# All head pairs of batch 0 first, then batch 1, with batch 1's MLP and norms laid between the experts

### What does this kernel compute?

```python
# x: (2, 1024, 128) float32, 16 heads of 64
def attn_a(x):                     # _ln: layer norm with scale and offset
    q, k, v = (_ln(x, s, b) @ W + bias for each of q, k, v)
    scores = q k^T / sqrt(128) + mask          # mask: -999 on the last key of the first query
    h = (softmax(scores) v) @ Wo + bo + x
    return gelu_tanh(_ln(h) @ W1 + b1) @ W2 + b2 + h
def attn_b(x):
    return (softmax(q k^T / 8) v) @ W_O + b_O
def ffn(x):                        # 8 experts of 128 -> 512 -> 128, and a shared one
    top_w, top_i = top_k(x @ gate_w + gate_b, 2)
    combine = softmax(top_w) placed at top_i
    out = sum_e combine[:, e] * (gelu(x @ w1[e] + b1[e]) @ w2[e] + b2[e])
    return out + gelu(x @ ws1 + bs1) @ ws2 + bs2
x = x + attn_a(_layernorm(x))
x = x + ffn(_layernorm(x))
x = x + attn_b(_layernorm(x))
return x + ffn(_layernorm(x))
```

### Which lines change?

Attention takes the eight head pairs of batch 0 in iterations 0 to 7 and those of batch 1 in 8 to 15; the buffers still alternate by iteration. So batch 1's tokens (groups 2 and 3) are first needed by iteration 8: their first norm goes into the prologue, their transposes and splits into iteration 0. Iteration 0 also keeps its score pairs out of the ring banks. The norm behind attention works on batch 0 in iteration 14, and its transposes are in iteration 15. The expert stage is cut into two halves, batch 0 (nine experts, unrolled) and batch 1 (nine experts, partly a loop), each expert over two groups; batch 1's norms, MLP and transposes are hung between units of the first half, and the norm and transposes of batch 0 for the next attention between units of the second. Gates are worked out for each half. Expert weights 0 and 1 are loaded after iteration 5, and x's groups 2 and 3 after the first weights.

```diff
@@ Attention.pe (act, dve, sp likewise) @@
-                with e.Fori(0, 6) as j:
-                    self.pe_iteration(e, 2 * j + 1, j, 1)
-                    self.pe_iteration(e, 2 * j + 2, j + 1, 0)
-                self.pe_iteration(e, 13, 6, 1)
-                self.pe_iteration(e, 14, 7, 0, feed=False)
+                for b in range(B):
+                    with e.Fori(0, 2) as j:
+                        for k in (1, 2):
+                            self.pe_iteration(e, 8 * b + 2 * j + k, 2 * j + k, b, k % 2)
+                    if b == 0:
+                        for n in (5, 6, 7, 8):
+                            self.pe_iteration(e, n, n % PAIRS, n // PAIRS)
+                self.pe_iteration(e, 13, 5, 1)
+                self.pe_iteration(e, 14, 6, 1, feed=False)
                 self.pe_iteration(e, 15, 7, 1, last=True, feed=False)
                 self.pe_pv(e, 15, 1, STEPS - 1)
+
+            def place(self, n, p, b, k):
+                if isinstance(n, int):
+                    return (n + k) % PAIRS, (n + k) // PAIRS
+                return p + k, b
...
-                        self.turn.pe(e, 2)
-                        self.turn.pe(e, 3)
-                e.wait_ge(*self.turn.ready(1, self.turn.n - 1))
+                e.wait_ge(*self.turn.ready(1))
...
                     if first and s == 0:
-                        self.pe_step_pair(e, n, b, s, first)
-                        e.wait_ge(self.turn.f32, 4 * self.turn.n)
-                        e.wait_ge(*self.turn.ready(3, 0))
-                        self.pe_qk(e, 0, p + b, 1 - b, self.RING)
-                        e.wait_ge(*self.turn.ready(3, min(1, self.turn.n - 1)))
+                        self.pe_step_pair(e, n, q, s, first)
+                        e.wait_ge(self.v_ready, 1)
+                        self.turn.pe(e, 2)
+                        self.pe_qk(e, 0, p1, b1, self.RING)
                     if s == 0 and not last:
...
+            def in_ring(self, n, s):
+                return s in self.IN_RING and not at(n, 0)
...
+            def act_turn(self, e, s):
+                k = s - 1
+                if 0 <= k < 2 * self.turn.n:
+                    self.turn.act(e, 2 + k // self.turn.n, k % self.turn.n)
...
+            UNITS = 2 * NE
+            NK = 2 * UNITS
+            HIGH = NK - 2
+            LOOP = (2, 7)
+
+            def __init__(self, name, turn, ready, gate_bank):
+                self.turn, self.ready_x, self.gate_bank = turn, ready, gate_bank
+                self.beside = {}
...
+            def experts(self, e, half, expert):
+                if half == 0:
+                    for ex in range(NE):
+                        expert(e, half, ex)
+                    return
+                for ex in range(self.LOOP[0]):
+                    expert(e, half, ex)
+                with e.Fori(*self.LOOP) as ex:
+                    expert(e, half, ex)
+                for ex in range(self.LOOP[1], NE):
+                    expert(e, half, ex)
...
+            def pe(self, e):
+                self.pe_up(e, 0, 0, 0)
+                for half in range(2):
+                    self.experts(e, half, self.pe_expert)
+
+            def pe_expert(self, e, half, ex):
+                for c in range(2):
+                    if c == 0:
+                        self.pe_up(e, half, ex, 1)
+                    elif not at(ex, NE - 1):
+                        self.pe_up(e, half, ex + 1, 0)
+                    elif half == 0:
+                        self.pe_up(e, 1, 0, 0)
+                    self.pe_down(e, half, ex, c)
+                    self.hook(e, "pe", half, ex, c)
...
+        norm_m = Norm("m", xn, tmp_m, [attn_a.y_done(g) for g in range(NG)])
+        turn_m = Turn("m", norm_m, [(ln_sb[:, 3, 0:1], ln_sb[:, 3, 1:2], xT32, None)], [7, 7, 7, 6],
+                      free={0: (attn_a.mrow_ready, 2 * NIT)})
         mlp = Mlp(turn_m, attn_a)
         norm_f1 = Norm("f1", x, xn, [(mlp.x_ready, g + 1) for g in range(NG)])
-        turn_f1 = Turn("f1", norm_f1, [(1.0, 0.0, None, xs[0])], [5, 6, 5, 6],
-                       free={0: (attn_a.rec_ready, 8 * NIT), 1: (attn_a.y_added, 2 * NIT)})
-        moe1 = Moe("moe1", turn_f1)
+        turn_f1 = Turn("f1", norm_f1, [(1.0, 0.0, None, xs[0])], [7, 5, 7, 6],
+                       free={1: (attn_a.rec_ready, 8 * NIT)})
+        turn_m.free[2] = (turn_f1.f32, 1)
+        moe1 = Moe("moe1", turn_f1, {0: [(w_lo, 2 * NE), (mlp.x_ready, 2)], 1: [(turn_f1.f32, 2)]}, (6, 7))
+        turn_m.free[3] = (moe1.gate, Moe.G_LG)
...
+        attn_a.between["act", 4] = together(act_norm_a, act_for_v)
+        attn_a.between["act", 7] = act_norm2_a
+        attn_a.between["dve", 4] = together(dve_stats_a, dve_for_v, dve_norm_a)
+        attn_a.between["dve", 6] = dve_norm2_a
...
+        attn_a.beside["act", 15, 7] = together(act_turns(turn_m, (1,)), act_last_weights)
         attn_a.beside["dve", 15, 7] = dve_last_weights
-        attn_a.beside["dve", 15, 3] = mlp.dve_b2
-
-        def act_norm(e, attn, norm):
-            for g in range(2):
-                norm.act_root(e, g)
-
-        def dve_norm(e, attn, norm):
-            for g in range(2):
-                norm.dve_stats(e, g)
-            for g in range(2):
-                norm.dve_norm(e, g)
-
-        for attn, norm in ((attn_a, norm_m), (attn_b, norm_f2)):
-            attn.beside["act", 15, 6] = lambda e, attn=attn, norm=norm: act_norm(e, attn, norm)
-            attn.beside["dve", 15, 6] = lambda e, attn=attn, norm=norm: dve_norm(e, attn, norm)
+        attn_a.beside["dve", 15, 2] = mlp.dve_b2
+        attn_a.beside["dve", 15, 3] = each(mlp.dve_h, (0, 1))
+        for attn, norm, turn in ((attn_a, norm_m, turn_m), (attn_b, norm_f2, turn_f2)):
+            attn.beside["dve", 14, 6] = together(dve_stats(norm, (0, 1)), dve_norms(norm, (0, 1)))
+            attn.beside["act", 14, 6] = act_roots(norm, (0, 1))
+            attn.beside["pe", 15, 6] = pe_turns(turn, (0,))
+            attn.beside["pe", 15, 7] = pe_turns(turn, (1,))
+            attn.beside["act", 15, 6] = act_turns(turn, (0,))
+        attn_b.beside["act", 15, 7] = act_turns(turn_f2, (1,))
+        attn_b.beside["dve", 15, 6] = dve_turns(turn_f2, (0,))
+        attn_b.beside["dve", 15, 7] = dve_turns(turn_f2, (1,))
+
+        for moe in (moe1, moe2):
+            for half in range(2):
+                k = (0, 12)[half]
+                moe.beside["pe", 0, k] = lambda e, moe=moe, half=half: moe.pe_gate(e, half)
+                moe.beside["dve", 0, k] = lambda e, moe=moe, half=half: moe.dve_gate(e, half)
+                moe.beside["act", 0, k + 1] = lambda e, moe=moe, half=half: moe.act_gate(e, half)
+                moe.beside["dve", 0, k + 1] = lambda e, moe=moe, half=half: moe.dve_gate_weights(e, half)
+
+        moe1.beside["dve", 0, 2] = dve_stats(norm_m, (2, 3))
+        moe1.beside["act", 0, 2] = act_roots(norm_m, (2, 3))
+        moe1.beside["dve", 0, 3] = together(dve_norms(norm_m, (2, 3)), each(mlp.dve_h, (2, 3)))
+        moe1.beside["pe", 0, 4] = pe_turns(turn_m, (2, 3))
+        moe1.beside["act", 0, 4] = act_turns(turn_m, (2, 3))
+        moe1.beside["pe", 0, 5] = lambda e: mlp.pe_up(e, 2)
+        moe1.beside["act", 0, 5] = lambda e: mlp.act(e, 2)
+        moe1.beside["pe", 0, 6] = lambda e: mlp.pe_up(e, 3)
+        moe1.beside["act", 0, 6] = lambda e: mlp.act(e, 3)
+        moe1.beside["pe", 0, 7] = each(mlp.pe_down, (2, 3))
+        moe1.beside["dve", 0, 8] = together(each(mlp.dve_down, (2, 3)), dve_stats(norm_f1, (2, 3)))
+        moe1.beside["act", 0, 8] = act_roots(norm_f1, (2, 3))
+        moe1.beside["dve", 0, 9] = dve_norms(norm_f1, (2, 3))
+        moe1.beside["pe", 0, 10] = pe_turns(turn_f1, (2, 3))
+        moe1.beside["act", 0, 10] = act_turns(turn_f1, (2, 3))
+        moe1.beside["dve", 0, 11] = dve_turns(turn_f1, (2, 3))
+
+        moe1.beside["dve", 1, 0] = dve_stats(norm_b, (0, 1))
+        moe1.beside["act", 1, 0] = act_roots(norm_b, (0, 1))
+        moe1.beside["dve", 1, 1] = dve_norms(norm_b, (0, 1))
+        moe1.beside["pe", 1, 2] = pe_turns(turn_b, (0, 1))
+        moe1.beside["act", 1, 2] = act_turns(turn_b, (0, 1))
+        moe1.beside["dve", 1, 3] = dve_turns(turn_b, (0, 1))
+        moe1.beside["act", 1, 14] = attn_b.act_weights
+        moe1.beside["dve", 1, 14] = attn_b.dve_weights
+        moe1.beside["dve", 1, 16] = dve_stats(norm_b, (2,))
+
+        moe2.beside["dve", 0, 2] = dve_stats(norm_f2, (2, 3))
+        moe2.beside["act", 0, 2] = act_roots(norm_f2, (2, 3))
+        moe2.beside["dve", 0, 3] = dve_norms(norm_f2, (2, 3))
+        moe2.beside["pe", 0, 4] = pe_turns(turn_f2, (2, 3))
+        moe2.beside["act", 0, 4] = act_turns(turn_f2, (2, 3))
+        moe2.beside["dve", 0, 5] = dve_turns(turn_f2, (2, 3))
...
+            load_x(0)
+            load_x(1)
+            for dst, name in ((ident, "ident"), (ident16, "ident16"), (mfirst, "mfirst"), (iota, "iota"), (ln_sb, "ln_sb")):
```

(109 more changed lines are left out.)

729 lines of the change are left out of this document (320 added, 409 removed).

### Where does the old version spend its time?

One profiled execution on the slowest core, in us unless ns is written; L12 is line 12 of the kernel. 1 busy time (PEld: TensorE's weight loads), 2 busy tenths in 40 slices (PEclk: granted clock), 3 DMA queues, 4 the chain that ended last, 5 costly groups with the idle time before them and its releaser, 6 DMA issues.

```text
span 1945.0 us, 38375 instructions
## 1 busy us (share of the span) xinstructions
PE 1832.3 (94%) x12032; PEld 837.3 (43%) x12032; DVE 1434.0 (74%) x3215; ACT 1239.0 (64%) x2010; POOL 1093.9 (56%) x460
## 2 busy tenths in 40 slices
PE   3799999999999997799987999999999999979999
PEld 1233333333333333577753333333333333346776
DVE  7466666666766789899984676767667676589997
ACT  5667766666776765544576667667667766554545
POOL 0587777878777784000004887778788777820000
PEclk9899999999999998899998999999999999989999
DMA  4111121111112211000002111221111122000000
GB/s 141 33 33 34 32 57 41 32 32 32 32 32 49 71 38 56 19 1 0 0 13 54 33 33 32 44 54 32 32 32 32 32 51 47 1 1 2 0 0 22
DMA packets 36357, 64.04 MB, mean 33 GB/s; under 512 B 6072, under 2 KB 17720, under 8 KB 36290
## 3 DMA queue, kind: packets, MB, share of 16 engines
q1 hardware_dynamic: 36290, 63.19, 13.8%
HBM read 11.66 MB, written 1.05 MB: 7 GB/s over the span
## 4 chain that ended last, share of the span: by engine, by line
PE 85%; DVE 7%; ACT 5%; issue 2%; DMA 0%; SPq 0%; POOL 0%; ACTq 0%; DVEq 0%; POOLq 0%
PE ps L558 23%; PE ps L486 12%; PE ps L487 11%; PE ps L515 7%; PE ps L1090 3%; PE ps L1091 3%; PE ps L1092 3%; PE ps L574 3%; PE ps L567 3%; PE ps L1072 3%; PE ps L1073 3%; PE ps L1074 3%; PE ps L533 2%; PE ps L535 1%; PE ps L534 1%
## 5 line engine op out<-in xcount | busy, mean ns | idle before, releaser
L898 POOL TENSOR_TENSOR acc<-acc,pt 128x1024 f32<-128x1024 f32 x384 | 934.8, 2434 | 252.5 <-ACT pt L657 235.9
L657 ACT ACTIVATE pt<-ps 128x512 f32<-128x512 f32 x1024 | 529.9, 608 | 313.6 <-PE ps L487 308.9
L558 PE MATMUL ps<-pt,vb 128*64 128x512 f32 x2048 | 500.8, 610 | 6.2 <-ACT pt L657 6.2
L486 PE MATMUL ps<-heads 128*128 128x512 f16 x1024 | 392.1, 383 | 8.5 <-DVE mxp L840 7.4
L487 PE MATMUL ps<-heads 67*128 67x512 f16 (+1 forms) x1024 | 389.9, 381 | 0.0
L840 DVE CUSTOM_DVE_ANT_0 mabs<-ps,mabs 128x512 f16<-128x512 f32 x512 | 332.6, 686 | 72.5 <-ACT mabs L665 72.5
L665 ACT ACTIVATE mabs<-ps 128x1024 f16<-128x1024 f32 x256 | 265.0, 1035 | 64.4 <-PE ps L515 54.8
L1151 ACT ACTIVATE pt<-ps,now_b 128x512 f32<-128x512 f32 x288 | 189.7, 690 | 176.1 <-PE ps L1074 173.1
L861 DVE RECIPROCAL att<-ps 128x128 f32<-128x128 f32 x256 | 225.5, 923 | 31.2 <-PE ps L567 27.6
L486 PEld LDWEIGHTS ps<-heads 128*128 128x128 f16 x1024 | 100.1, 98 | 335.9 <-issue 152.2
L558 PEld LDWEIGHTS ps<-pt,vb 128*64 128x64 f32 x2048 | 125.0, 137 | 254.8 <-issue 181.4
(11 more groups left out here) (146 smaller groups left out, 2481.1 us busy)
## 6 DMA issues: line engine op xcount, KB each, us to landing
heads<-pair SPq DMA_DIRECT2D x160, 256.0 KB, 4.7
heads<-qh SPq DMA_DIRECT2D x32, 256.0 KB, 4.7
stage<-in_fw SPq DMA_DIRECT2D x16, 256.0 KB, 3.5
heads<-mrow SPq DMA_DIRECT2D x128, 1.0 KB
x<-in_x SPq DMA_DIRECT2D x4, 256.0 KB, 3.2
acc<-in_wa SPq DMA_DIRECT2D x2, 512.0 KB, 6.1
acc<-in_wb SPq DMA_DIRECT2D x2, 512.0 KB, 3.7
out<-x SPq DMA_DIRECT2D x4, 256.0 KB, 2.3
```

Of the source, the lines that this page charges most:

```text
L486: nc.tensor.matmul(o, hb[:, h, KA, keys], hb[:, h, QA, queries], start=True, stop=False)
L558: last = nc.tensor.matmul(ps[HD * h:HD * h + HD, 4, :], vb[b][:, kt, HD * h:HD * h + HD], pt[:, u % 4, h, :], start=(kt == 0), stop=(kt == ...
L657: nc.scalar.activation(pt[:, u % 4, h, :], ps[:, 2 * (u % 2) + h, :], ACT.Exp, scale=self.scale).then_inc(self.probs, 1)
L898: nc.gpsimd.tensor_tensor(acc[:, c], one, pt[:, u % 4], ALU.add).then_inc(self.summed, 1)
```

### How long did it take before?

| | before |
|---|---|
| time, median of 3 | 1948.29 us |
| profiled execution's own time | 1947.13 us |
| its span | 1945.0 us |
| TensorE (PE) busy | 1832.3 us, 94% |
| VectorE (DVE) busy | 1434.0 us, 74% |
| ScalarE (ACT) busy | 1239.0 us, 64% |
| GpSimd (POOL) busy | 1093.9 us, 56% |
| mean granted TensorE clock | 0.977 |
| chain that ended last | PE 85%, DVE 7%, ACT 5% |

### What was expected?

TensorE was taken to bound both attention stages and, by a hair, both expert stages, with gains in the seams: 12 + 16 + 7 = 35 us, so 1948 becomes 1914 us, range 1895 to 1934.

### What happened to the run time?

Run time went up by 0.92%.

| | before | after |
|---|---|---|
| median | 1947.77 us (4 runs) | 1966.62 us (4 runs, 1963.78 to 1967.78) |
| ratio, 95% interval | | 1.0092, 1.0075 to 1.011 |
| span of the profiled execution | 1945.0 us | 1966.0 us |
| TensorE / VectorE / ScalarE busy | 1832.3 / 1434.0 / 1239.0 us | 1832.5 / 1440.9 / 1242.9 us |
| mean granted TensorE clock | 0.977 | 0.978 |

The account below looks back on a forecast made before the run.

Parts of the forecast that it names:

- The start: First 120 us: transposes of groups 2 and 3 leave the queue's front, with a single 10.6 us norm wait; 12 us won.
- The middle: Attention-to-expert seams: only batch 0's MLP and norm remain; about 10 us return as TensorE waits in experts; 16 us won.
- a reserve of 32 us: VectorE's 20 us idle in two seams plus 12 us of norm and add in last attention steps; 16 counted won.
- The end: Last 265 us: batch 0's transposes and norms run inside the last attention iteration; 7 us won.
- The other side: Slower, chance 0.05: laid-in VectorE bursts cost experts 30 us instead of 10, first attention iteration 12 and 6 more; 1952 us.

### Why was the prediction wrong?

The prediction was 1914 us, faster by 35, with a range of 1895 to 1934; the kernel took 1966.62 us, slower by 19 (ratio 1.0092).

**The main cause of the outcome.** Batch 1's work left the seam between attention and the experts and came down in stages that had no room for it, at places in the queues where it held up the work behind it. The move itself was a wash: the seam became 15.6 us shorter, having lost 15.8 us of VectorE's work, and the first expert stage 17.2 us longer, having gained 10.6 us of it. With VectorE's laid-in work cut by 8.2 us that stage was 8.1 us shorter. The net loss came from places in the queues: with ScalarE's laid-in pieces one expert unit later, the norm of iteration 14 cut over two steps, and the first norm of batch 1 and the loads of its tokens put back ahead of the weights, the kernel does the same work in the same order of batches and took 1946.92 us, 0.9989 of the time before. That is 20 us less than the changed kernel, as much as the whole loss. The parts do not each return to what they were: the start is then 5.6 us faster than before, and iterations 1 to 13 of attention a, which no edit touched, stay 3.9 us slower.

**The start, counted as 12 us won, gave nothing.** The prediction took a wait of 10.6 us for the transposes of token groups 2 and 3. It was one wait, as long as the longest, and in time it is the first thing that TensorE does: the kernel's first transposes, which wait for the norm of groups 0 and 1. After the change it is still 10.4 us. What the change did move, the first norm of groups 2 and 3, had stood where VectorE waited for weights; now it stood in the chain of the first row maxima, with ScalarE's root waiting in front of ScalarE's copies, and GpSimd's first sum of attention a came at 60.0 us instead of 52.9. With this norm and the loads of its tokens back in their old place the first sum came at 52.2 us and the kernel took 1960.66 us. By the start of iteration 1 that kernel was 4.7 us ahead of the kernel before: the rest of the new start, with the transposes of groups 2 and 3 in iteration 0, had something to give, less than half of the 12 us, and the moved norm and loads used it up.

**The middle, counted as 16 us won, lost 8.** From iteration 14 of attention a to attention b's first sum it took 371.7 us before and 379.7 after. The prediction had the mechanism of the experts right, that moved work lands on a VectorE with 3% to spare. It gave 10 us back for it, and the stage gave 17.2: 10.6 us of VectorE's added work at its full length, and 6.6 us in which VectorE stood idle longer than before. The missed part is what a piece of laid-in work does beside its own length: it crosses from VectorE to ScalarE and back, or from TensorE to ScalarE and back, and each engine takes its queue in order. VectorE's waits for the next GELU outside the last expert grew from 1.6 to 17.2 us. A unit later for ScalarE's pieces took 3.6 us off the stage, and 14 table loads fewer in it took off 5.2 us; with the three changes of place together VectorE's idle time there was 27.4 us, nearly the 26.7 from before. The Trainium skill says, in "TensorE: Matmul & The Clock Gate", section "Architectural detail: the array is 16× 32×32, not 1× 128×128", that ScalarE's and VectorE's queues are strictly first in, first out. The trace agrees: in iteration 14 the root's table load began at 704.70 us, the root waited for VectorE's statistics, and the next exponential behind it began at 713.19 us, 8.5 us later.

**VectorE's idle time was taken for free room.** The prediction counted 20 us of VectorE's idle time in the seams and 12 us of norm and add in attention as a reserve of 32 us. From iteration 14 to attention b's first sum VectorE was as busy as before, 324.5 us before and 323.7 after, and idle 8.8 us longer, 56.0 us instead of 47.2. So none of that idle time was filled; that it belongs to the serial chain of batch 0, and that a laid-in chain adds its own, is the likely reading. The last two iterations, with the norm laid into iteration 14, took 6.4 us more in attention a and 6.6 us more in attention b, though VectorE has room on average there, since the exponentials waited behind the norm's root. Cut over two steps the norm gave back 4.1 and 3.2 us, 3.4 us of the first went again in the seam, and that kernel took 1964.69 us. What makes up the rest of the 6.4 and 6.6 us was not isolated.

**The end, counted as 7 us won, gave 3.4 us**, and the 6.6 us just named were paid for it: from iteration 14 of attention b to the end it took 312.2 us, 3.2 more than before.

**The other side.** The one sentence for a slower kernel gave 1952 us, 15 us less than measured. Its first half, laid-in work costs more than its length, held, though not at twice the length: 17.2 us for 10.6 us of VectorE's work, where 10 had been counted. Its second, that the first attention iteration would cost the start's 12 us and 6 more, did not: by the start of iteration 1 the changed kernel was 0.9 us behind. What it lacked was iteration 14, at both attentions. The chance of 0.05 for slower was too small for a change that lays so many chains across engines into other stages.

**What stays open.** Attention b's first iteration took 51.9 us after the change, 49.1 to 50.0 in four of the seven kernels edited from it and 51.7 to 51.9 in the other three, 47.4 before; what sets it was not isolated. Nor was TensorE's share: a cut of 2.8 us of its products in the experts came with 2.3 us less time. Iterations 1 to 13 of attention a took 561.5 to 561.8 us in every kernel with the new order and 557.5 before. Of these 4 us, 1.6 lie in the second half of iteration 13, where the granted clock was 0.93 instead of 1.00; the rest is open. The norm and the loads of the start were not put back one by one.

### What carries over to other kernels?

When work moves out of a seam into a full stage, count it there at full length on every engine that is full, and then look at each hand-over: an instruction that waits for another engine holds up all that stands behind it in its own queue, so put it one unit after its input is sure to be there. A wait in a list has no place in time; before a gain is hung on it, find its start. An engine's average room in a stage does not say whether it has room at the step where the work is put.

### What did the runs show of the hardware beyond that?

A switch of ScalarE's table cost little more than its load. One load is 1283 ns in each profile, and 14 instructions fewer made ScalarE 18.4 us less busy, 1.3 us each. The Trainium skill, "ScalarE: Activation LUTs", section "What ACT_TABLE_LOAD costs", gives the same 1283 ns for the load, and 2.66 us for a switch with its drain. In this trace the load began at 704.70 us right behind a copy that ended at 704.68, and the reload behind the roots (711.89 to 713.17) was followed by an exponential at 713.19, so here the drain does not show, and the measurement decides.

A VectorE instruction on an eighth of the columns takes far more than an eighth of the time. With 16 columns instead of 128 a scaling took 290 ns instead of 342 and the statistics of a token tile 162 instead of 279; with 64 instead of 512 the low part of a transpose took 218 ns instead of 687. So VectorE was busy 8.2 us less where 13 had been expected. TensorE's float32 products show the same: 262 ns with 16 columns and 277 ns with 128.

The granted clock fell once the stall had begun. In iteration 14 of attention a TensorE was busy 2.62 of the 4 us from 704 us on, at a clock of 1.00, and 1.19 of the next 4, at 0.78. From 712 to 720 us the clock was 0.50, the lower of the two levels (1.2 GHz), also in the second half of it, where TensorE was busy without a gap; from 720 to 724 us it was 0.94. Over the last two iterations the clock was 0.93 in attention a and 0.95 in attention b after the change, 0.97 and 1.00 before.
